# Unused identity products in TensorE's waits of a fused Perceiver layer on eight cores

## The chip, the cores and the metric

One Trainium2 chip, all eight of its cores (two dies of four). Every core runs the same program on its own four of the 32 sequences, and no core talks to another. The metric is the device time in microseconds of the slowest core, from the start of the program to its end.

## The reference

The layer is three residual blocks, one after the other, on x (32 sequences of 64 tokens, width 256):

```python
x = x + xattn(layernorm(x), ctx)   # 16 query heads of 128, 4 key/value heads; keys: 128 context rows and the own 64 tokens (causal)
x = x + scan(layernorm(x))         # h = exp(dt*A)*h + dt*B*x ; y = sum_n h*C + D*x, 16 states for each of 256 channels
x = x + ffn(layernorm(x))          # self-attention of 16 heads of 128 (causal), then a mixture of 16 experts, 6 chosen, and a shared one
```

Cross-attention normalises q and k with their root mean square and rotates them by rope:

```python
q = rms_norm(x @ wq, q_norm_w); k = rms_norm(x @ wk, k_norm_w); k_ctx = rms_norm(ctx @ wk_ctx, k_norm_w)
q = q * cos + rotate_half(q) * sin; k = k * cos + rotate_half(k) * sin
out = softmax(q @ concat(k_ctx, k).T / sqrt(128) + mask) @ concat(v_ctx, v) @ wo
```

## The kernel before, in words

A core holds its 256 tokens as two tiles of 128 partitions. A float32 product is made of three fp32r products of high and low halves (`product`, L126): the weights' high half is rounded by ScalarE (`Weights.round`, L110), the low half is their difference, made by VectorE or GpSimd (`Weights.rest`, L115). The weights come in pieces of 512 KB through SyncE's queue into a ring of 12 slots.

The program is four blocks (cross-attention, scan, self-attention, experts), each with one hand-written instruction list for each engine. All engines meet between two blocks. Within a block they wait for each other by counting semaphores, and each engine takes its list strictly in the order written. TensorE's list is the one touched here.

**Cross-attention** runs 8 steps s = 0..7, one for each pair of key/value group and token tile (`XA_ORDER`). `run(s)` on TensorE is, in order: `project_q(s + 2)` (L126), `p_turn(s, 0)` (L852: transposes of the probabilities of the first batch half, which GpSimd has scaled, L729), `project_context(s + 2)`, `p_turn(s, 1)` (the second half, scaled by ScalarE, L470), `q_turn(s + 1)` (L823), `values(s, 0)` (L862, L863), `k_turn(s + 1)` (L830, L832), `values(s, 1)`, `project_kv(s + 2)`, `scores(s + 1)` (L843, L844), and the output projection into `xa_ACC` (L126). In steps 6 and 7 nothing is left to project, so the three projections fall out and the two `p_turn` stand side by side. In their place step 6 has the transposes of the first scan tile (`first.turn`, L201) and, at its end, `first.project` (L214, L217), step 7 has `first.expand` (L240). After step 7 comes `first.turn_u` (L267).

Ahead of step 0 stands a prologue: three identity products, `x_turn(0)` (L759), five identity products, `first_query` (L802), `first_context` (L815, which waits for weight piece 1: its high half from ScalarE for 8 products, then its low half from GpSimd for 4), `project_kv(0)`, `project_q(1)` and so on.

**The scan** runs 16 batches q of four states. TensorE's loop makes the input of batch q + 2 (L1098), spreads C for q + 1 (`spread_c`, L1107) and adds the finished batch q - 2 into the output bank (`add_up`, L1114). Its tail is `add_up(14)` and `add_up(15)`; VectorE makes their operands (L1037), then adds the whole output bank to X (L1059), and the block ends. Self-attention's block begins with six identity products on TensorE.

`keep_warm` (L130 to L134) issues n products of the identity with itself, float32, 128x128, into a PSUM bank that nobody reads. Each shows as two records of the profile.

Of the kernel before, what the change touches and what calls it, by code (L numbers as in the profile page):

```python
# [34 lines left out]
HI, LO = 0, 1  # L35
# [94 lines left out]
def keep_warm(pe, bank, ident, n):  # L130


    for _ in range(n):
        pe.matmul(bank[:, 0:P], ident[:], ident[:], start=True, stop=True)  # L134
# [7 lines left out]
def refill(pe, use, *read):  # L142

    bank, before = use
    for sems in read:
        if before:
            pe.wait_ge(sems[bank], before)
    return bank
# [144 lines left out]
XA_STEPS = len(XA_ORDER)  # L293
# [12 lines left out]
def cross_attention(nc, X, xd, d, w, tables, first):  # L306
# [6 lines left out]
    with ExitStack() as ctx:  # L313
        k = Kit(nc, ctx, "xa")
        sb, sem, sems = k.sb, k.sem, k.sems
        ident, ident_r, mask_r = tables["ident"], tables["ident_r"], tables["xmask_r"]
# [23 lines left out]
        S = [k.ps(f"S{b}", [P, 2, KEYS]) for b in range(2)]  # L340
# [413 lines left out]
        def _(pe):  # L754
# [11 lines left out]
            def project_q(s):  # L766
                g, t = step(s)
                bank = refill(pe, j_use["q", s], J_act, J_dve)
                pe.wait_ge(*w.ready(piece["q", g]))
                for c in range(KD):  # L770
                    mm = product(pe, J[bank][:, :], lambda a: XT[:, a, c, t * P:(t + 1) * P], lambda a: wq(a, g, c), c == 0, c == KD - 1)
                mm.then_inc(J_full[bank], 1)

            def project_context(s):
                g, t = step(s)
                bank = refill(pe, j_use["ctx", s], J_act, J_dve)
                pe.wait_ge(*w.ready(piece["kv", g]))
                pe.wait_ge(ct_full, t + 1)
                for b in range(2):
                    at = (2 * t + b) * CTX  # L780
                    for c in range(KD):
                        mm = product(pe, J[bank][:, b * 256:(b + 1) * 256], lambda a: CT[:, a, c, at:at + CTX],
                                     lambda a: wkv(a, g, c, 1), c == 0, c == KD - 1)
                mm.then_inc(J_full[bank], 1)
# [21 lines left out]
            def first_context():  # L806

                bank = refill(pe, j_use["ctx", 0], J_act, J_dve)
                for (a, b), part in (((HI, HI), (ct_hi, 1)), ((LO, HI), (ct_full, 1)), ((HI, LO), w.ready(piece["kv", 0]))):
                    pe.wait_ge(*part)  # L810
                    if b == HI:
                        pe.wait_ge(w.rounded, piece["kv", 0] + 1)
                    for batch in range(2):
                        for c in range(KD):
                            mm = pe.matmul(J[bank][:, batch * 256:(batch + 1) * 256], CT[:, a, c, batch * CTX:(batch + 1) * CTX], wkv(b, 0, c, 1),  # L815
                                           start=(a, b, batch, c) == (HI, HI, 0, 0), stop=(a, b) == (HI, LO) and c == KD - 1, skip_group_check=True)
                mm.then_inc(J_full[bank], 1)
# [29 lines left out]
            def p_turn(s, b):  # L847
                pe.wait_ge(pr_full[b], s + 1)
                bank = refill(pe, t_use["p", s, b], T_read)
                for part, col in ((0, CKEY[b].start), (1, (0, LEN)[b])):  # L850
                    for pair in range(2):
                        mm = pe.transpose(T[bank][:, part * 256 + pair * P:part * 256 + (pair + 1) * P],  # L852
                                          PR[b][:, pair, col:col + P], ident[:])
                mm.then_inc(T_full[bank], 1)
# [10 lines left out]
            def run(s):  # L865
                g, t = step(s)
                if s + 2 < XA_STEPS:
                    project_q(s + 2)
                p_turn(s, 0)
                if s + 2 < XA_STEPS:  # L870
                    project_context(s + 2)
                p_turn(s, 1)
                if s + 1 < XA_STEPS:
                    q_turn(s + 1)
                if s == TILE0_LAST + 2:
                    first.expand(pe, scan_banks[0])
                values(s, 0)
                if s + 1 < XA_STEPS:
                    k_turn(s + 1)
                if s == TILE0_LAST + 1:  # L880
                    refill(pe, j_use["scan0"], J_act, J_dve)
                    first.turn(pe, scan_banks[0])
                values(s, 1)
                if s + 2 < XA_STEPS:
                    project_kv(s + 2)
                if s + 1 < XA_STEPS:
                    scores(s + 1)
                if s == TILE0_LAST + 1:
                    pe.wait_ge(x_full, 1)
                pe.wait_ge(*w.ready(piece["o", g]))  # L890
                for passes, parts in ((EARLY, ot_hi), (LATE, ot_full)):
                    pe.wait_ge(parts, s + 1)
                    for h in range(REP):

                        mm = product(pe, ACC[:, t, :], lambda a: OT[:, a, h, :], lambda a: wo(a, g, h),
                                     s == 0 and h == 0, g == NG - 1 and h == REP - 1, passes, skip_group_check=True)
                mm.then_inc(wo_done, 1)
                if s == TILE0_LAST + 1:
                    refill(pe, j_use["scan1"], J_act, J_dve)
                    first.project(pe, scan_banks[1])  # L900
# [1 line left out]
            pe.wait_ge(tables["ident_in"], 16)  # L902
            keep_warm(pe, S[0].rearrange("p a n -> p (a n)"), ident, 3)
            x_turn(0)
            keep_warm(pe, S[0].rearrange("p a n -> p (a n)"), ident, 5)
            first_query()
            first_context()
            project_kv(0)
            project_q(1)
# [38 lines left out]
def selective_scan(nc, X, w, tables, first):  # L948
# [9 lines left out]
    Q = NT * PER_TILE  # L958
# [3 lines left out]
    with ExitStack() as ctx:  # L962
# [120 lines left out]
        @block.tensor  # L1083
        def _(pe):
            def skip(t):

                pe.wait_ge(inputs[t].xf_full, 1)
                for j in range(KD):

                    pe.matmul(Y[:, t, j, :], inputs[t].XF[:, j, :], diag[:, j, :], start=t == 0 and j == 0, stop=False, skip_group_check=True)  # L1090

            def make_input(q):

                t, half, _ = batch(q)
                pe.wait_ge(b_diagonal, q // KD + 1)
                if q >= BB_RING:
                    pe.wait_ge(state_full, q - BB_RING + 1)
                pe.matmul(BX[q % BB_RING][:, :], inputs[t].UT[:, half, :], on_diagonal[q // KD][:], start=True, stop=True).then_inc(bx_full, 1)  # L1098

            def spread_c(q):  # L1100
                t, _, states = batch(q)
                if q % PER_TILE == 0:
                    pe.wait_ge(inputs[t].bc_full, 1)
                if q >= 2:
                    pe.wait_ge(cy_full, q - 1)
                for m, n in enumerate(states):
                    mm = pe.matmul(CB[q % 2][:, m, :], SEL[:, DSTATE + n, :], inputs[t].BC[:, :], start=True, stop=True)  # L1107
                mm.then_inc(cb_full, 1)

            def add_up(q):  # L1110
                t, half, _ = batch(q)
                pe.wait_ge(*sums_ready(q))
                for m in range(2):
                    mm = pe.matmul(Y[:, t, half, :], cs[q % RING][:, m, :], ident[:], start=False,  # L1114
                                   stop=q % PER_TILE >= PER_TILE - KD and m == 1, skip_group_check=True)
                mm.then_inc(y_full, 1)

            pe.wait_ge(tables["converted_in"], 16 * len(CONVERTED_TABLES))
            pe.wait_ge(tables["diag_full"], 1)
            pe.wait_ge(first.xf_full, 2)  # L1120
            for q in range(2):
                make_input(q)
            for q in range(2):
                spread_c(q)
            skip(0)
            for q in range(Q):
                if q + 2 < Q:
                    if q + 2 == PER_TILE:
                        pe.wait_ge(second.xf_full, 2)
                    make_input(q + 2)  # L1130
                if 2 <= q + 1 < Q:
                    spread_c(q + 1)
                if q >= 2:
                    add_up(q - 2)
                if q == 0:
                    second.turn(pe, M[0])
                if q == 1:
                    second.project(pe, M[1])
                if q == 3:
                    second.expand(pe, M[0])  # L1140
                    skip(1)
                if q == 5:
                    second.turn_u(pe, M[1])
            for q in (Q - 2, Q - 1):
                add_up(q)


def self_attention(nc, X, X2, d, w, tables):
# [635 lines left out]
```

## Time and profile before

| | |
|---|---|
| time, three runs | 294.89, 307.92 and 308.4 us, median 307.92 us |
| the profiled execution's own time | 295.53 us |
| its span, slowest core (core 5) | 293.2 us |
| spans of cores 0 to 7 | 292.6, 291.2, 292.1, 291.9, 290.4, 293.2, 292.2, 292.0 us |
| TensorE busy on core 5 | 263.4 us, 90% of the span |
| VectorE, ScalarE, GpSimd busy | 178.4, 178.4, 151.7 us |

The page is of core 5, and other cores' rows say so. A row of the timeline has start, length, engine, line, operation, output and inputs, the count of records, and in brackets the engine's idle time before it with what ended it. PEclk is the granted clock of TensorE as a share of full speed: 1.00 is 2.4 GHz and 0.50 is 1.2 GHz.

### The profile page before, as it was taken

How to read it: one execution, taken by the hardware profiler on the slowest of the kernel's cores; microseconds unless marked ns; L12 is line 12 of the kernel's file. 1: busy time of each engine (PE TensorE's matmuls, PEld its weight loads, DVE VectorE, ACT ScalarE, POOL GpSimd, SP SyncE). 2: the span in 40 equal slices, each digit the busy share in tenths (PEclk: the TensorE clock that was granted, in tenths of full speed). 3: DMA queues.
4: the chain of work that ended last, by engine and by line, in shares of the span. 5: the costliest groups of instructions: out<-in, count | busy, mean ns of one | idle time of the engine just before them, and what ended most of it. 6: DMA issues, size and time to landing. Idle time of an engine off the chain costs nothing. (4 is left out here: it accounts for less than half of the span.)

```text
span 293.2 us, 5510 instructions; the slowest of 8 cores (290.4 to 293.2 us)
## 1 busy us (share of the span) xinstructions
PE 263.4 (90%) x1900; PEld 238.6 (81%) x1900; DVE 178.4 (61%) x415; ACT 178.4 (61%) x563; POOL 151.7 (52%) x161
## 2 busy tenths in 40 slices
PE   4777999899999696999888999999998899999995
PEld 3566889789888594656577999999997799999994
DVE  2678467476477556999953443455434547767762
ACT  1576986978978575789113555665454566655631
POOL 3296469855755543676300578666654044433342
PEclk9959999999999799999959999999999999999999
DMA  5998673440253021100000204332126135563001
GB/s 141 299 336 295 110 200 94 116 158 2 72 178 111 0 73 29 46 2 0 0 2 0 72 2 148 125 110 77 52 88 225 45 103 168 165 171 99 2 0 36
DMA packets 9882, 28.95 MB, mean 99 GB/s; under 512 B 1184, under 2 KB 2592, under 8 KB 9632
## 3 DMA queue, kind: packets, MB, share of 16 engines
q1 hardware_dynamic: 9024, 26.16, 28.1%
q0 software_dynamic: 688, 2.39, 3.5%
q8 instruction: 15, 0.25, 0.4%
q14 instruction: 11, 0.09, 0.1%
q10 hardware_dynamic: 144, 0.07, 0.1%
HBM read 29.13 MB, written 0.26 MB: 100 GB/s over the span
## 5 line engine op out<-in xcount | busy, mean ns | idle before, releaser
L115 POOL TENSOR_TENSOR w_low<-w_raw,w_high 128x1024 fp32r<-128x1024 f32 (+1 forms) x24 | 53.7, 2240 | 7.3 <-ACT w_high L110 6.2
L110 ACT ACTIVATE w_high<-w_raw 128x1024 fp32r<-128x1024 f32 (+1 forms) x53 | 50.1, 948 | 7.7 <-DMA w_raw<-w_attn_dram 7.7
L1609 POOL TENSOR_TENSOR me_HH<-me_hw,me_HH 128x256 fp32r<-128x256 f32 x25 | 22.2, 888 | 37.4 <-ACT me_HH L1513 37.2
L115 DVE TENSOR_TENSOR w_low<-w_raw,w_high 128x768 fp32r<-128x768 f32 (+1 forms) x29 | 31.9, 1101 | 4.0 <-ACT w_high L110 4.0
L1348 POOL TENSOR_TENSOR sa_PR<-sa_PR,sa_rinv 128x256 f32<-128x256 f32 x16 | 9.8, 613 | 30.9 <-DVE sa_rinv L1290 30.9
L126 PE MATMUL sa_J<-sa_HT,w_high 128*128 128x256 f32 x128 | 24.9, 292 | 0.9 <-DVE sa_HT L1313 0.9
L126 PE MATMUL me_ACC<-w_high,me_HH 128*128 128x256 f32 x100 | 22.5, 288 | 0.2
L1513 ACT ACTIVATE me_HH<-me_hw 128x256 fp32r<-128x256 f32 x25 | 10.4, 418 | 19.0 <-DVE me_hw L1582 18.7
L126 PE MATMUL xa_J<-w_high,xa_XT 128*128 128x256 f32 (+1 forms) x60 | 19.7, 380 | 1.5 <-DVE xa_XT L554 0.9
L126 PEld LDWEIGHTS sa_J<-sa_HT,w_high 128*128 128x128 f32 x128 | 19.7, 191 | 1.1 <-DVE sa_HT L1313 1.1
L1229 ACT ACTIVATE sa_PR<-sa_S,sa_nmax 128x128 f32<-128x128 f32 x32 | 11.5, 363 | 14.1 <-DVE sa_nmax L1285 14.1
L1044 DVE TENSOR_TENSOR_SCAN ss_state<-ss_decay,ss_BX 128x512 f32<-128x512 f32 x16 | 19.4, 1210 | 0.7 <-PE ss_BX L1098 0.7
L126 PE MATMUL me_G<-me_HT,w_high 128*128 128x256 f32 x100 | 19.2, 284 | 0.3 <-issue 0.3
L1007 ACT ACTIVATE ss_decay<-si_dt,A 128x126 f32<-128x126 f32 x64 | 19.1, 386 | 0.3 <-PEq L313 0.3
L126 PE MATMUL me_U<-me_HT,w_high 128*128 128x256 f32 x100 | 19.1, 283 | 0.0
L1582 DVE TENSOR_TENSOR me_hw<-me_C,me_hu 128x256 f32<-128x256 f32 x22 | 9.3, 425 | 15.5 <-PE me_C L1638 15.4
L126 PE MATMUL sa_J<-sa_HT,w_low 128*128 128x256 f32 x64 | 18.1, 283 | 0.0
L126 PEld LDWEIGHTS me_ACC<-w_high,me_HH 128*128 128x128 f32 x100 | 17.2, 191 | 0.9 <-POOL me_HH L1609 0.4
L709 POOL TENSOR_TENSOR xa_qn<-xa_t,xa_rs 128x512 f32<-128x512 f32 (+1 forms) x16 | 15.7, 984 | 4.2 <-ACT xa_rs L436 2.5
L464 ACT ACTIVATE xa_PR<-xa_S,xa_nmax 128x192 f32<-128x192 f32 x32 | 13.0, 421 | 7.6 <-DVE xa_nmax L601 7.6
L1285 DVE TENSOR_REDUCE sa_nmax<-sa_S 128x2 f32<-128x256 f32 x16 | 6.8, 425 | 17.5 <-PE sa_S L1380 17.5
L1261 ACT ACTIVATE sa_OT<-sa_PO 128x256 fp32r<-128x256 f32 x16 | 6.2, 385 | 16.6 <-PE sa_PO L1426 16.6
(261 smaller groups left out, 864.0 us busy)
## 6 DMA issues: line engine op xcount, KB each, us to landing
w_raw<-w_attn_dram SPq DMA_DIRECT2D x28, 512.0 KB, 5.9
w_raw<-w_moe_dram SPq DMA_DIRECT2D x25, 384.0 KB, 3.2
sel_e<-sel_e_dram POOLq DMA_DIRECT2D x1, 1408.0 KB, 8.4
sel_bc<-sel_bc_dram POOLq DMA_DIRECT2D x1, 768.0 KB, 11.0
xa_ctx_raw<-ctxT_dram SPq DMA_DIRECT2D x2, 256.0 KB, 9.0
plain<-plain_dram SPq DMA_DIRECT2D x1, 324.0 KB, 17.3
X<-x_dram SPq DMA_DIRECT2D x2, 128.0 KB, 7.0
xa_tab<-rope_norm_dram SPq DMA_DIRECT2D x1, 256.0 KB, 8.3
```

Source lines behind the costliest of these rows:

```text
L110: act.activation(self.part(HI, j), self.raw(j), ACT.Copy).then_inc(self.rounded, 1)
L115: engine.tensor_tensor(self.part(LO, j), self.raw(j), self.part(HI, j), ALU.subtract).then_inc(self.ready(j)[0], 1)
L126: last = pe.matmul(out, lhs(a), rhs(b), start=start and (a, b) == THREE[0], stop=stop and (a, b) == THREE[-1], **kw)
L464: act.activation(PR[b][:, pair, :], S[b][:, pair, :], ACT.Exp, bias=nmax[b][:, pair:pair + 1], accum_out=rsum[b][:, pair:pair + 1]).then_i ...
L709: return pool.tensor_tensor(qn[s % 2][:, heads, :], t1[s % 2][:, heads, :], rs[s % 2][:, heads, None].broadcast_to([P, heads.stop - heads. ...
L1007: last = act.activation(decay[q % DECAY_RING][:, m, :, 1:], inputs[t].dt[:, half, :].rearrange("p (b l) -> p b l", l=LEN)[:, :, 1:], ACT.E ...
L1044: dve.tensor_tensor_scan(state[q % RING][:].rearrange("p m t -> p (m t)"), decay[q % DECAY_RING][:].rearrange("p m b l -> p (m b l)"), BX[ ...
L1229: last = act.activation(PR[h % 2][:, t, :], S[h % 2][:, t * P:(t + 1) * P], ACT.Exp, bias=nmax[h % 2][:, t:t + 1], accum_out=rsum[h % 2][: ...
L1348: pool.tensor_tensor(PR[h % 2][:], PR[h % 2][:], rinv[h % 2][:, :, None].broadcast_to([P, NT, P]), ALU.mult).then_inc(pr_full, 1)
L1513: act.activation(HH[i % 2][:, HI], hw[i % 2][:], ACT.Copy).then_inc(hh_hi, 1)
L1582: dve.tensor_tensor(hw[i % 2][:], C[c_bank(i)][:, 0:TOKENS], hu[i % 2][:], ALU.mult).then_inc(hw_full, 1)
L1609: pool.tensor_tensor(HH[i % 2][:, LO], hw[i % 2][:], HH[i % 2][:, HI], ALU.subtract).then_inc(hh_full, 1)
```

## The change

It adds calls of `keep_warm` at nine places of TensorE's list, and nothing else; the lists of the other engines stay as they are.

```diff
@@ first_context
                 for (a, b), part in (((HI, HI), (ct_hi, 1)), ((LO, HI), (ct_full, 1)), ((HI, LO), w.ready(piece["kv", 0]))):
+                    if (a, b) == (HI, LO):
+                        keep_warm(pe, S[0].rearrange("p a n -> p (a n)"), ident, 3)
                     pe.wait_ge(*part)
@@ run(s) of cross-attention
                 if s + 2 < XA_STEPS:
                     project_q(s + 2)
+                else:
+                    if s == XA_STEPS - 2:
+                        refill(pe, j_use["scan0"], J_act, J_dve)
+                    keep_warm(pe, scan_banks[0], ident, 7)
                 p_turn(s, 0)
                 if s + 2 < XA_STEPS:
                     project_context(s + 2)
+                else:
+                    keep_warm(pe, scan_banks[0], ident, 3)
                 p_turn(s, 1)
@@ prologue of cross-attention
             x_turn(0)
-            keep_warm(pe, S[0].rearrange("p a n -> p (a n)"), ident, 5)
+            keep_warm(pe, S[0].rearrange("p a n -> p (a n)"), ident, 8)
             first_query()
+            keep_warm(pe, S[0].rearrange("p a n -> p (a n)"), ident, 10)
             first_context()
@@ TensorE's loop of the scan
                 if q >= 2:
                     add_up(q - 2)
+                if q >= Q - 2:
+                    keep_warm(pe, M[0], ident, 4)
@@
             for q in (Q - 2, Q - 1):
                 add_up(q)
+                keep_warm(pe, M[0], ident, (3, 5)[q % 2])
```

How TensorE's list stands in step 7 of cross-attention. Before, from the end of `first.project` on:

```order
L214 MATMUL xa_J<-si_XF,plain 32x128 x2
L217 MATMUL xa_J<-plain,si_XF 128x16 x2
L852 MATMUL xa_T<-ident,xa_PR 128x128 x8
L240 MATMUL xa_J<-si_DL,plain 128x128 x2
L862 MATMUL xa_PO<-xa_PT,xa_VC 128x256
```

And now:

```order
L214 MATMUL xa_J<-si_XF,plain 32x128 x2
L217 MATMUL xa_J<-plain,si_XF 128x16 x2
L134 MATMUL xa_J<-ident 128x128 x7
L854 MATMUL xa_T<-ident,xa_PR 128x128 x4
L134 MATMUL xa_J<-ident 128x128 x3
L854 MATMUL xa_T<-ident,xa_PR 128x128 x4
L240 MATMUL xa_J<-si_DL,plain 128x128 x2
L864 MATMUL xa_PO<-xa_PT,xa_VC 128x256
```

Ten identity products now stand ahead of and between the two `p_turn` (now L854), and `first.expand` and `values` come after all ten.

How TensorE's list stands at the scan's end, from the last `spread_c` (now L1116) and `add_up` (now L1123) to the next block. Before:

```order
L1107 MATMUL ss_CB<-si_BC,sel_bc 128x128 x4
L1114 MATMUL ss_Y<-ident,ss_cs 128x128 x8
L962 UNCONDITIONAL_BRANCH
L1352 UNCONDITIONAL_BRANCH
L134 MATMUL sa_S<-ident 128x128 x6
```

And now:

```order
L1116 MATMUL ss_CB<-si_BC,sel_bc 128x128 x4
L1123 MATMUL ss_Y<-ident,ss_cs 128x128 x2
L134 MATMUL ss_M<-ident 128x128 x4
L1123 MATMUL ss_Y<-ident,ss_cs 128x128 x2
L134 MATMUL ss_M<-ident 128x128 x4
L1123 MATMUL ss_Y<-ident,ss_cs 128x128 x2
L134 MATMUL ss_M<-ident 128x128 x3
L1123 MATMUL ss_Y<-ident,ss_cs 128x128 x2
L134 MATMUL ss_M<-ident 128x128 x5
L971 UNCONDITIONAL_BRANCH
```

Eleven products stand between the four `add_up` of batches 12 to 15, and five behind the last of them, ahead of the block's end.

## Rows read from the trace of the kernel before

**Rows 1.** All cores: span and mean granted clock, two of the eight.

```profile
core 4: 290.4 us, clock 0.988
core 5: 293.2 us, clock 0.971
```

**Rows 2.** Windows, TensorE, core 5: window, length, busy (count), PEclk, DMA share, GB/s.

```profile
14.00:20.00 6.00, 4.97 (x18) 0.50 1.04 345
99.00:102.00 3.00, 3.00 (x11) 0.51 0.00 0
147.00:153.00 6.00, 4.97 (x22) 0.50 0.01 3
154.00:293.00 139.00, 130.95 (x1087) 1.00 0.28 89
```

**Rows 3.** Timeline, core 5, the prologue.

```profile
6.46 2.34 PE L134 MATMUL xa_S<-ident 128*128 128x128 f32 x10
10.48 0.63 PE L802 MATMUL xa_J<-w_high,xa_XT 128*128 128x512 f32 x2
11.80 0.69 DVE L562 TENSOR_TENSOR xa_t<-xa_J,xa_cosw 128x512 f32<-128x512 f32 x1
13.06 2.36 POOL L115 TENSOR_TENSOR w_low<-w_raw,w_high 128x1024 fp32r<-128x1024 f32 x1 [6.18 <-ACT w_high L110]
13.12 1.54 PE L815 MATMUL xa_J<-w_high,xa_CT 128*128 128x256 f32 x8 [2.02 <-ACT w_high L110]
15.47 1.22 PE L815 MATMUL xa_J<-w_low,xa_CT 128*128 128x256 f32 x4 [0.81 <-POOL w_low L115]
29.98 0.60 PE L852 MATMUL xa_T<-ident,xa_PR 128*128 128x128 f32 x4
```

**Rows 4.** Timeline, core 3, the same place.

```profile
12.88 2.37 POOL L115 TENSOR_TENSOR w_low<-w_raw,w_high 128x1024 fp32r<-128x1024 f32 x1 [6.04 <-ACT w_high L110]
28.82 0.61 PE L852 MATMUL xa_T<-ident,xa_PR 128*128 128x128 f32 x4
```

**Rows 5.** Timeline, core 5, steps 6 and 7 of cross-attention.

```profile
96.73 1.39 PE L852 MATMUL xa_T<-ident,xa_PR 128*128 128x128 f32 x8 [1.90 <-POOL xa_PR L729]
98.98 1.02 PE L823 MATMUL xa_T<-ident,xa_qn 128*128 128x128 f32 x4 [0.86 <-ACT xa_PT L489]
108.12 1.07 PE L852 MATMUL xa_T<-ident,xa_PR 128*128 128x128 f32 x8
112.21 0.36 PE L126 MATMUL xa_ACC<-w_high,xa_OT 128*128 128x256 f32 x1 [0.78 <-ACT xa_OT L501]
```

**Rows 6.** Timeline, core 4, steps 6 and 7.

```profile
96.22 1.39 PE L852 MATMUL xa_T<-ident,xa_PR 128*128 128x128 f32 x8 [1.89 <-POOL xa_PR L729]
100.66 0.41 PE L201 MATMUL xa_J<-ident,si_xn 128*128 128x128 f32 x2 [0.37 <-DVE si_xn L196]
106.50 1.07 PE L852 MATMUL xa_T<-ident,xa_PR 128*128 128x128 f32 x8
```

**Rows 7.** Timeline, core 5, from the scan's last additions into self-attention.

```profile
146.76 2.29 PE L1114 MATMUL ss_Y<-ident,ss_cs 128*128 128x128 f32 x8 [0.65 <-DVE ss_cs L1037]
155.67 0.50 PE L126 MATMUL sa_J<-sa_HT,w_high 128*128 128x256 f32 x2 [0.95 <-DVE sa_HT L1313]
```

**Rows 8.** Timeline, core 1, the same place.

```profile
144.19 1.28 PE L1114 MATMUL ss_Y<-ident,ss_cs 128*128 128x128 f32 x8
146.12 0.71 PE L1114 MATMUL ss_Y<-ident,ss_cs 128*128 128x128 f32 x4 [0.65 <-DVE ss_cs L1037]
147.18 0.71 PE L1114 MATMUL ss_Y<-ident,ss_cs 128*128 128x128 f32 x4 [0.35 <-DVE ss_cs L1037]
147.93 0.69 DVE L1059 TENSOR_TENSOR X<-ss_Y,X 128x512 f32<-128x512 f32 x1 [0.81 <-PE ss_Y L1114]
148.93 1.58 PE L134 MATMUL sa_S<-ident 128*128 128x128 f32 x12 [1.03 <-PEq L962]
153.69 0.51 PE L126 MATMUL sa_J<-sa_HT,w_high 128*128 128x256 f32 x2 [0.94 <-DVE sa_HT L1313]
```

## The prediction

> **What bounds the kernel now.** I read the spans and clocks of the cores first. All eight run the same program, and the lowest mean clock, 0.971, goes with the longest span, 293.2 us, the highest, 0.988, with the shortest, 290.4 us [rows 1]. Then the windows of TensorE on core 5 by time: it is at 0.50, the level of 1.2 GHz, in three stretches (14 to 20, 99 to 102, 147 to 153 us) and at 1.00 in the longest one, 154 to 293 us, where it is busy 130.95 of 139 us [rows 2]. So the last half is TensorE's own work at full clock and nothing in the change touches it; what can be had lies in the three low stretches. Then the timeline around each: what TensorE did before its clock fell. Ahead of the first it had waited 2.02 us and then 0.81 us [rows 3], ahead of the second 1.90 and 0.86 us [rows 5], ahead of the third 0.65 us [rows 7] after shorter waits in the scan. The added products stand in or near these waits. Since each stage hands its delay on to the next through TensorE's list, I price every addition in that list and every low stretch by how much later the next stage starts.
>
> **One product.** Twelve records, six products, last 1.58 us at 1.00 [rows 8]; less 0.17 us for the tail of the last one (my estimate from the four transposes of 0.60 us, 0.11 us each, [rows 3]) that is 0.235 us each. At the lower level ten records, five products, last 2.34 us [rows 3], less 0.2: 0.43 us each.
>
> **The prologue** gets 3 products more before `first_query`, 10 behind it and 3 before the low-half products. First: the eight products start at 6.46 as now and, at 0.43 us, hand over at about 9.9, 1.3 us later than the five do. The last `first_query` products end now at 11.11 (10.48 + 0.63), and VectorE, which reads them, comes to them only at 11.80 [rows 3]. On core 5 the clock rises while they run, so the six products that follow take 0.22 us each instead of partly 0.43, and they end near 11.6: the cover holds and the cost is 0. If the clock were still low they would end at 12.6, 0.8 us beyond the cover. Second: ten products at 0.235 us run from 11.4 to 13.75, and `first_context` could have begun at 13.12, so it starts 0.6 us late. It pays that back: its eight high-half products then end near 14.7, three idle ones near 15.4, and the low half comes from GpSimd at 15.42 (13.06 + 2.36) [rows 3], which is what the rest waits for. Cost 0. What is won is the clock after that. Core 3 shows it: there the clock fell only after `project_kv(0)`, and from the start of the same GpSimd instruction to step 0's first transposes it takes 15.94 us (28.82 - 12.88), core 5 takes 16.92 us (29.98 - 13.06) [rows 3, 4]. **Gain 1.0 us**, bounds 0 (the clock falls as before) and 1.4 us (no low stretch at all, my allowance for the part that core 3 still ran slowly). Per-core: core 3 itself gains nothing here.
>
> **Step 6** gets 7 products ahead of its first `p_turn` and 3 ahead of its second. The first seven, 1.65 us, fit into the wait of 1.90 us: cost 0. The second `p_turn` waits for nothing but 0.3 us inside the run of eight transposes (1.39 us for eight, against 1.07 us in step 7 where they never wait [rows 5]), so 0.70 us of products in a gap of 0.32 us makes it 0.4 us late. Its reader is VectorE's copy, and behind that in VectorE's list stands the normalised scan tile for which TensorE waits 0.37 us on core 4, at full clock [rows 6]: that wait grows by the same 0.4. `q_turn(7)` has cover, it waits 0.86 us for ScalarE. **Cost 0.4 us.** The gain: from step 6's first transposes to step 7's it takes 11.39 us on core 5 (108.12 - 96.73, [rows 5]) and 10.28 us on core 4, whose clock stayed up (106.50 - 96.22, [rows 6]). **Gain 1.1 us**; bound below 0.
>
> **Step 7** gets the same ten products, but there is no wait for them to fill. The eight transposes follow `first.project` at 108.12 without a wait, and last 1.07 us, back to back [rows 5]; the clock is at 1.00. Ten products at 0.235 us put `first.expand` and both `values` 2.35 us later. The wait of 0.78 us that follows is for ScalarE's copy of what `values` has made [rows 5], so it moves along and absorbs nothing, and so do the steps from `first.expand` to the scan's input. **Cost 2.35 us**, bounds 1.2 us (if half were hidden by a chain that I don't see) and 4.3 us (at the lower level).
>
> **The scan's end** gets 4 + 4 + 3 + 5. The records of core 1 at full clock [rows 8]: `add_up(12)` and `(13)` are one piece of 1.28 us from 144.19, `(14)` starts at 146.12, `(15)` at 147.18. Now: (12) 144.19 to 144.64, four products to 145.58, (13) to 146.03, four products to 146.97: `add_up(14)` is 0.85 us late. Three products more, and (15) starts at 148.12, **0.94 us late**, and VectorE's last addition with it. The five behind it end at 149.9. VectorE ends at 148.87 + 0.69 = 149.56, and the next block begins 0.31 us after VectorE's end (148.93 - 148.62): if all engines must arrive, TensorE is now last by **0.35 us**. Together 1.3 us; bounds 0.9 (the five cost nothing) and 4.0 us (at the lower level 16 products take 6.9 us, and the gaps there hold 2.8 us now: 1.0 ahead of `add_up(14)`, 0.6 ahead of `(15)`, 1.2 up to the next block). The gain is the third low stretch: from `add_up(14)` to self-attention's first product core 5 takes 8.91 us (155.67 - 146.76, [rows 7]), core 1, not slowed, 7.57 us (153.69 - 146.12, [rows 8]). **Gain 1.3 us** on core 5, nothing on cores that never fell there.
>
> **The sum.** On core 5: -1.0 + 0.4 - 1.1 + 2.35 + 1.3 - 1.3 = +0.65 us. But the time is that of the slowest core, and the gains differ from core to core while the costs are common: 0.4 + 2.35 + 1.3 = 4.05. Core 4 has only the prologue's fall to win: 290.4 + 4.05 - 1.0 = 293.45 us. Cores like core 1, with the first two falls, get 4.05 - 2.1 = +1.95, so core 2 at 292.1 us goes to about 294.05. The slowest is then near 294.0, +0.8 on 293.2. On the profiled execution's 295.53 us that makes **296.3 us**. The median shown is 307.92 us, 12.4 us above the profiled execution; one of the three runs, 294.89, lies near it and two lie at 308. My sum is made against 295.53.
>
> **The rivals.** *Falls gone, products hidden.* If step 7's chain to the scan has slack on ScalarE or VectorE that the idle times don't show, half of its 2.35 us and the scan's 0.35 us go: 296.3 - 1.2 - 0.35 = 294.8, with the prologue's 1.4 instead of 1.0 us 294.4 us. Against it: TensorE is busy without a break there. *Slower: the clock falls in spite of the products.* The three falls come at different places on different cores, core 4 having one and core 5 three, so on eight cores it is enough that one still falls. Place: steps 6 and 7, where the gaps after the change are still 0.5 us and more. Its price is that nothing is given back: all costs, 4.05 us, on core 5's 293.2 us: 299.6 us, and if the scan's sixteen products also meet the lower level, 2.7 us more: 302.3 us. It decides from the point at which the gains (3.4 us on core 5) are less than the 4.05 us of products. *The high level.* The same program was timed at 294.89 and at 308 us, and the profile doesn't tell which level a new median will show; if it is the upper, 307.92 + 0.8 = 308.7 us. A busier TensorE on all eight cores could also bring it about, a price of 12.4 us. In the trace all cores are busy at once from 154 to 293 us, and the granted clock there is 1.00 [rows 2]. The Trainium skill, TensorE: Matmul & The Clock Gate, section "Seeing it yourself", says that once three cores of a die run dense matmuls a current limit takes the die to 13/16 of its clock; this trace does not show it, in the busiest stretch of the program.
>
> **How the numbers follow.** The forecast, costs and gains nearly cancelling, has 0.42. Hidden products: 0.08. The clock that still falls: 0.18, of which 0.05 reaches 2% above. The upper level: 0.32. The forecast's own range is 294.3 to 299 us. The range over all cases is 294 to 309 us: the lower edge from the second case, the upper from the fourth. Compared like with like, the level drops out. Faster by over 2% (under 289.6 us) would take twice the 3.4 us of gains at no cost: 0.02. Slower by over 2% (over 301.4 us): 0.07, the lower-level products, and some for a busier chip. 2% is about what a measurement of this kernel can tell from no change. Within it: 0.91.
>
> **What would show it.** In the changed profile: in the prologue PEclk at 1.00 from 14 to 20 us and step 0's first transposes 15.9 us after GpSimd's instruction at 13; in step 6 a gap under 0.3 us before the first transposes, PEclk at 1.00 through 99 to 102, 10.7 us to step 7's (10.28 + 0.4), plus 1.65 for the seven products that stand ahead of them: 12.3; from step 7's `first.project` to the scan's first product 2.35 us more than now; `add_up(15)` 0.94 us later behind the last `spread_c`; mean clocks of 0.99 and more on all cores. I am wrong if step 7's ten products do not move `first.expand`, if a core still shows 0.50 after 14 us, or if the last five move nothing.

## The result, and the profile after

The changed kernel takes **295.73 us** (median of 22 runs, 295.01 to 322.03); the kernel before, timed beside it on the same chip, 307.44 us (22 runs, 294.15 to 309.56). Twelve of those 22 runs lie some 13 us higher, and one of the changed kernel's lies 26 us higher, with a granted clock of 0.83 to 0.91 on cores 4 to 7 where the other four cores had 0.997 or more; the comparison leaves these thirteen out. The ratio of like runs is **1.0025, 95% interval 1.0015 to 1.0035**: no change by the 2% measure, and slower by a quarter of a per cent, 0.7 us. The profiled execution took 295.40 us (before 295.53).

Spans and clocks of four of the eight cores, changed kernel, beside [rows 1]:

```profile
core 0: 292.6 us, clock 1.000
core 4: 292.1 us, clock 0.998
core 5: 292.4 us, clock 0.997
core 7: 293.6 us, clock 1.000
```

And a line of the page, which is of core 7 (the granted clock in 40 slices, a 9 is 90% or more):

```profile
PEclk9999999999999999999999999999999999999999
```

In this execution the clock stays up on every core, 0.997 to 1.000 where it was 0.971 to 0.988, and yet the slowest core's span went from 293.2 to 293.6 us. Core 4, which had the highest clock before, went from 290.4 to 292.1 us. So the low stretches are gone and something as large has taken their place. (Over the other twenty executions that are compared, the mean clock of a core fell under 0.99 twice, to 0.987 and 0.988; each time that core was the slowest of its execution, and these two took longest, 296.59 and 296.49 us.) The three windows of core 5 in which TensorE stood at 0.50 [rows 2], at their new places, and the long one behind them (window, length, busy (count), clock, DMA share, GB/s):

```profile
12.00:20.00 8.00, 5.67 (x37) 1.00 0.98 314
97.00:100.00 3.00, 2.35 (x15) 1.00 0.00 0
145.00:151.00 6.00, 5.70 (x52) 1.00 0.00 0
155.00:290.00 135.00, 130.07 (x1080) 1.00 0.30 90
```

**Steps 6 and 7**, timeline of TensorE, core 5, changed kernel (start, length, instruction, idle time before with what ended it), beside [rows 5, 6]:

```profile
92.97 1.72 PE L134 MATMUL xa_J<-ident 128*128 128x128 f32 x14
95.02 0.66 PE L854 MATMUL xa_T<-ident,xa_PR 128*128 128x128 f32 x4 [0.33 <-POOL xa_PR L729]
95.51 0.83 PE L134 MATMUL xa_J<-ident 128*128 128x128 f32 x6
96.18 0.60 PE L854 MATMUL xa_T<-ident,xa_PR 128*128 128x128 f32 x4
97.28 0.63 PE L825 MATMUL xa_T<-ident,xa_qn 128*128 128x128 f32 x4 [0.49 <-ACT xa_PT L489]
99.47 0.41 PE L201 MATMUL xa_J<-ident,si_xn 128*128 128x128 f32 x2 [0.37 <-DVE si_xn L196]
...
105.31 1.81 PE L134 MATMUL xa_J<-ident 128*128 128x128 f32 x14
106.95 0.60 PE L854 MATMUL xa_T<-ident,xa_PR 128*128 128x128 f32 x4
107.39 0.83 PE L134 MATMUL xa_J<-ident 128*128 128x128 f32 x6
108.06 0.60 PE L854 MATMUL xa_T<-ident,xa_PR 128*128 128x128 f32 x4
108.50 0.61 PE L240 MATMUL xa_J<-si_DL,plain 128*128 128x128 f32 x4
```

In step 6 the first seven products fill the wait of 1.90 us down to 0.33, the next three cut the 0.86 us to 0.49, and the wait for `si_xn` is 0.37 us, as it was at full clock [rows 6]. From step 6's first transposes to where step 7's could start it is 105.31 - 95.02 = 10.29 us; core 4 took 10.28 us before. In step 7 nothing waits, and all ten products stand in line: 1.64 us ahead of the first transposes, 0.67 us between the two halves.

**The scan's end**, TensorE and VectorE's last addition, core 5, changed kernel, beside [rows 7, 8]:

```profile
144.00 0.40 PE L1116 MATMUL ss_CB<-si_BC,sel_bc 96*128 96x128 bf16 x4 [0.81 <-DVE ss_cy L1041]
144.23 0.66 PE L1123 MATMUL ss_Y<-ident,ss_cs 128*128 128x128 f32 x4
146.96 0.61 PE L1123 MATMUL ss_Y<-ident,ss_cs 128*128 128x128 f32 x4
147.41 0.83 PE L134 MATMUL ss_M<-ident 128*128 128x128 f32 x6
148.08 0.61 PE L1123 MATMUL ss_Y<-ident,ss_cs 128*128 128x128 f32 x4
148.53 1.28 PE L134 MATMUL ss_M<-ident 128*128 128x128 f32 x10
148.73 0.69 DVE L1068 TENSOR_TENSOR X<-ss_Y,X 128x512 f32<-128x512 f32 x1 [1.56 <-PE ss_Y L1123]
150.10 1.58 PE L134 MATMUL sa_S<-ident 128*128 128x128 f32 x12 [0.30 <-PEq L971]
154.87 0.39 PE L126 MATMUL sa_J<-sa_HT,w_high 128*128 128x256 f32 x1 [0.95 <-DVE sa_HT L1325]
```

No `add_up` waits for its operand any more: the products run past the moments at which the operands are ready. From the last `spread_c` to self-attention's first product it is 10.87 us. And the last five products hold the block's end: TensorE ends at 149.81, VectorE at 149.42, and the next block's first product on TensorE stands at 150.10, 0.30 us behind TensorE's end by the row's bracket.

I cut each core's time into stages by seven points, the start of GpSimd's `Weights.rest` at 11 to 13 us and six of TensorE's list. Means over the eight cores of one profiled execution, in us, of the two kernels and of the runs told below:

| kernel | prologue to step 0 | steps 0 to 6 | step 6 to 7 | step 7 to scan | scan | last `spread_c` to self-attention |
|---|---|---|---|---|---|---|
| before | 16.82 | 66.73 | 11.46 (10.28 to 12.68) | 7.71 | 28.83 | 10.03 (9.73 to 11.07) |
| changed | 16.23 | 66.72 | 11.93 | 8.22 | 28.83 | 10.87 |
| changed, again | 16.63 | 66.74 | 11.93 | 8.21 | 28.83 | 10.88 |
| without step 7's | 16.66 | 66.74 | 10.28 | 7.65 | 28.83 | 10.87 |
| without the scan end's | 16.12 | 66.73 | 11.92 | 8.22 | 28.83 | 10.06 (9.73 to 11.07) |
| step 7's alone | 16.67 | 66.73 | 13.35 (12.10 to 14.30) | 8.25 | 28.83 | 10.27 |
| step 6's alone | 16.96 | 66.71 | 10.29 | 7.65 | 28.83 | 10.03 |
| prologue's alone | 16.44 | 66.72 | 10.98 | 7.67 | 28.83 | 10.18 |
| fitted | 16.14 | 66.73 | 10.28 | 7.65 | 28.83 | 9.74 |

The stages that hold no added product in any version agree to 0.03 us, so the others can be read to a tenth, the prologue's to its spread. Changed less before: -0.59, +0.47, +0.51, +0.84, together +1.2 us on the mean core. The mean span grew by less in these two executions (291.95 to 292.66 us), mostly because GpSimd's instruction, from which the table counts, came 0.35 us earlier (12.61 to 12.26 us). Over more executions, the changed kernel again and the kernel before beside it have mean spans of 292.6 and 291.0 us, +1.5 us, while the median time rose by 0.6 us. The time is that of the slowest of eight cores, and falls that differ from core to core lengthen the slowest more than the mean; that this is the whole difference is not shown.

### The profile page after: what moved, and what is told of

It is laid out like the page before. It is cut to its first block and busy times, and to the rows that moved or that the text cites. A ratio compares the mean times of both kernels' runs of the same rounds, so it can differ in the third digit from the quotient of the medians.

```text
span 293.1 us, 5719 instructions; the slowest of 8 cores (291.5 to 293.6 us)
## 1 busy us (share of the span) xinstructions
PE 266.7 (91%) x2004; PEld 243.9 (83%) x2004; DVE 177.2 (60%) x415; ACT 178.3 (61%) x563; POOL 151.7 (52%) x161
## 5 line engine op out<-in xcount | busy, mean ns | idle before, releaser
L126 PE MATMUL xa_J<-w_high,xa_XT 128*128 128x256 f32 (+1 forms) x60 | 18.3, 357 | 2.1 <-DVE xa_XT L554 0.9
```

The costliest lines, as they stand in the source:

```text
L126: last = pe.matmul(out, lhs(a), rhs(b), start=start and (a, b) == THREE[0], stop=stop and (a, b) == THREE[-1], **kw)
```

## The experiments

Each run's ratio is to the kernel before timed beside it. The runs came in three sets (step 7, the scan's end and the fitted version; the forced orders; the last four), and their kernels before took 294.76, 294.34 and 294.76 us, so ratios of different sets that differ by 0.002 are not told apart. All ratios below are within 2% of 1, which is no change by the 2% measure; they are read by their 95% intervals.

The theory: the falls are gone, and what they gave back is spent by products that stand where TensorE has no wait (step 7, the scan's end). Its rivals: the products are hidden and the time goes elsewhere; or the clock needs every one of them.

**Step 7's ten products taken away.**

```diff
-                else:
-                    if s == XA_STEPS - 2:
-                        refill(pe, j_use["scan0"], J_act, J_dve)
+                elif s == XA_STEPS - 2:
+                    refill(pe, j_use["scan0"], J_act, J_dve)
                     keep_warm(pe, scan_banks[0], ident, 7)
...
```

> The changed kernel without its ten identity products in step 7 of cross-attention; all others stay. My theory: they stand on TensorE's path, 2.3 us of pure delay (in the changed kernel's trace 1.64 us for the seven and 0.67 us for the three), so the span falls by 2.3 us and the ratio to the kernel before from 1.0025 to about 0.995, with the granted clock still at 1.00 through steps 6 and 7, since it stood at 1.00 there in the kernel before without them. Rival: they hold the clock up behind step 6, and without them it falls on some cores in step 7 or at the start of the scan; then at most 1 us is won, ratio 0.999 or more, and a stretch at 0.50 stands between 103 and 118 us.

Measured: 293.49 us, ratio **0.9948** (0.9928 to 0.9967); all clocks 0.997 or more. The stage up to step 7 and the one behind it shrink by 1.65 and 0.57 us, together 2.2 us; the ratio is 0.0077 below the changed kernel's, 2.3 us. These ten guard nothing: without them no core's mean clock is under 0.997 in the profiled execution.

**The scan end's sixteen taken away.**

```diff
-                if q >= Q - 2:
-                    keep_warm(pe, M[0], ident, 4)
...
-                keep_warm(pe, M[0], ident, (3, 5)[q % 2])
```

> The changed kernel without its sixteen identity products at the scan's end. My theory: they delay the block's end by 1.1 us on every core (6.10 us from the last spread of C to self-attention's first identity product, against 4.97 us on core 1 before) and give back at most 1.3 us on the cores whose clock would fall. The slowest core is one that falls in some executions: span between 0.3 and 1.1 us shorter than the changed kernel's, ratio 0.999 to 1.0015, and 0.50 seen around 147 us on one to three cores. Rival: the falls cost more than the products, then the ratio is over 1.003.

Measured: 295.22 us, ratio 1.0021 (0.9999 to 1.0044), a little above what I expected and not to be told from the changed kernel. Spans and clocks of two cores, and the window of core 1 around its fall:

```profile
core 1: 293.0 us, clock 0.988
core 7: 290.8 us, clock 1.000
```

```profile
144.00:155.00 11.00, 8.43 (x44) 0.69 0.00 0
```

Core 1 falls and is now the slowest: 11.07 us for the last stage instead of 9.73. Three of eight cores fell, by 0.6 to 1.3 us, and five stood at 9.73. Here the products are wanted, but the changed kernel's sixteen cost every core 1.14 us to save the fallen ones up to 1.3.

**Step 7's ten added to the kernel before, alone.**

```diff
+                if s == XA_STEPS - 1:
+                    keep_warm(pe, scan_banks[0], ident, 7)
                 p_turn(s, 0)
...
+                if s == XA_STEPS - 1:
+                    keep_warm(pe, scan_banks[0], ident, 3)
                 p_turn(s, 1)
```

> The kernel before with the ten identity products of step 7 alone added. My theory: 2.3 us of delay with nothing given back, ratio 1.008, and from step 7's end of the first projection to its expansion 3.2 us instead of 0.9. Rival: ScalarE's or VectorE's chain to the scan hides part of it, ratio 1.004 or less.

Measured: 297.25 us, ratio **1.0075** (1.005 to 1.0101), 2.2 us. Added or removed, they weigh the same, so there is no slack in the chain from step 7 to the scan. This run also shows that they come too late for the fall that they stand beside. Core 4, timeline and windows:

```profile
96.02 1.39 PE L852 MATMUL xa_T<-ident,xa_PR 128*128 128x128 f32 x8 [1.89 <-POOL xa_PR L729]
108.68 1.81 PE L134 MATMUL xa_J<-ident 128*128 128x128 f32 x14
```

```profile
94.00:97.00 3.00, 1.03 (x8) 1.00 0.02 8
97.00:102.00 5.00, 4.13 (x18) 0.54 0.00 0
```

The fall comes after step 6's wait of 1.89 us, 11 us ahead of the products.

**A fitted version: products only where TensorE waits.** Step 7's are gone, the scan's end gets nine instead of sixteen, sized to its gaps.

```diff
-                if q >= Q - 2:
+                if q == Q - 1:
                     keep_warm(pe, M[0], ident, 4)
...
                 add_up(q)
-                keep_warm(pe, M[0], ident, (3, 5)[q % 2])
+                keep_warm(pe, M[0], ident, (2, 3)[q % 2])
...
```

> The changed kernel without step 7's ten products, and at the scan's end only 4, 2 and 3 instead of 4, 4, 3 and 5: 4 behind the addition of batch 13, 2 behind 14, 3 behind 15, so that they fit into the gaps of 1.0, 0.6 and 1.2 us that the kernel before has there. My theory: the clock stays at 1.00 on all cores and the block's end is not later than in the kernel before; 2.3 + 1.1 us less than the changed kernel, ratio 0.991. Rival: with nine products instead of sixteen the clock falls at the scan's end on some cores again, ratio 0.994 to 0.996.

Measured: 292.15 us, ratio **0.9905** (0.9887 to 0.9922), spans 288.5 to 289.7 us. The scan's end, core 5:

```profile
141.19 1.28 PE L1122 MATMUL ss_Y<-ident,ss_cs 128*128 128x128 f32 x8
142.30 1.06 PE L134 MATMUL ss_M<-ident 128*128 128x128 f32 x8
143.19 0.64 PE L1122 MATMUL ss_Y<-ident,ss_cs 128*128 128x128 f32 x4
144.18 0.71 PE L1122 MATMUL ss_Y<-ident,ss_cs 128*128 128x128 f32 x4
144.73 0.83 PE L134 MATMUL ss_M<-ident 128*128 128x128 f32 x6
145.92 1.58 PE L134 MATMUL sa_S<-ident 128*128 128x128 f32 x12 [0.36 <-PEq L970]
```

`add_up(15)` comes 144.18 - 140.95 = 3.23 us after the last `spread_c`, as before (147.18 - 143.96 = 3.22 on core 1), and the stage takes 9.74 us on every core, the value of a core that never fell. Nine products keep the clock up as well as sixteen and cost nothing. The kernel that lacks only step 7's products took 293.49 us in the same set of runs, so the fitting of the scan's end gives 1.34 us of the gain.

**The prologue: who comes first, VectorE or GpSimd?** Here the mean gain was 0.6 us, between 0 and 1.2 by core, where I had said 1.0. Two kinds of cores stand in the changed kernel's trace. Core 4, then core 5:

```profile
12.17 2.37 POOL L115 TENSOR_TENSOR w_low<-w_raw,w_high 128x1024 fp32r<-128x1024 f32 x1 [5.50 <-ACT w_high L110]
16.99 1.04 ACT L110 ACTIVATE w_high<-w_raw 128x1024 fp32r<-128x1024 f32 x1
18.27 1.19 DVE L115 TENSOR_TENSOR w_low<-w_raw,w_high 128x1024 fp32r<-128x1024 f32 x1
18.50 1.65 POOL L709 TENSOR_TENSOR xa_qn<-xa_t,xa_rs 128x384 f32<-128x384 f32 x1
```

```profile
11.52 2.39 POOL L115 TENSOR_TENSOR w_low<-w_raw,w_high 128x1024 fp32r<-128x1024 f32 x1 [5.33 <-ACT w_high L110]
12.75 1.06 ACT L110 ACTIVATE w_high<-w_raw 128x1024 fp32r<-128x1024 f32 x1 [1.31 <-DMA w_raw<-w_attn_dram]
16.92 1.04 ACT L110 ACTIVATE w_high<-w_raw 128x1024 fp32r<-128x1024 f32 x1
17.95 0.83 POOL L709 TENSOR_TENSOR xa_qn<-xa_t,xa_rs 128x384 f32<-128x384 f32 x1
18.20 1.65 DVE L115 TENSOR_TENSOR w_low<-w_raw,w_high 128x1024 fp32r<-128x1024 f32 x1
18.73 1.17 POOL L698 TENSOR_TENSOR xa_rstd<-xa_mv,xa_lneps 128x1 f32<-128x1 f32 x1
```

Both at clock 1.00. On core 4 step 0 begins 15.72 us after GpSimd's instruction, on core 5 16.75 us. On core 4 VectorE's subtraction begins first and takes 1.19 us; on core 5 GpSimd's scaling is first, the subtraction takes 1.65 us. So I formed the theory that this order is worth the whole 1.0 us, and forced it: GpSimd waits for VectorE's subtraction of weight piece 3,

```diff
                 def norms(s):
...
+                    if s == 0:
+                        pool.wait_ge(*w.ready(3))
                     scaled(slice(4, 7))
```

> The changed kernel, in which GpSimd waits, before it scales step 0's keys (L709, 384 wide), until VectorE has made weight piece 3's low half (L115). What it tests: in the changed kernel's trace all cores have the clock at 1.00 in the prologue, and yet from GpSimd's piece 1 to step 0's first transposes it is 15.7 us on cores 1, 4 and 6, on which VectorE's L115 started first (1.19 us long), and 16.7 us on cores 0, 2, 5 and 7, on which GpSimd's L709 started first (L115 then 1.65 to 1.79 us, and GpSimd's 1-wide addition behind it 1.17 us). My theory: this order is worth 1.0 us and the clock only 0.25 us. Then all cores have 15.7 to 15.9 us here and the ratio is 0.999 to 1.000. Rival: the added wait costs what the order gains, since GpSimd's chain to the keys is as long; then 16.7 us stays and the ratio is 1.0025 or more.

and in the other direction, VectorE waits until GpSimd has scaled:

```diff
+            dve.wait_ge(qn_full, 2)
             w.rest(dve, 3)
```

> The changed kernel with the opposite order forced: VectorE waits, before it makes piece 3's low half, until GpSimd has scaled step 0's keys. My theory: all cores have 16.7 us or a little more from GpSimd's piece 1 to step 0's first transposes, also those that had 15.7; the slowest core already had that order, so the ratio is 1.003 to 1.005. Rival (the clock or the arrival of the weights makes the difference between the cores, and not the order): some cores keep 15.7 us.

Measured: vector first 295.56 us, ratio 1.0049 (1.0026 to 1.0071); GpSimd first 296.08 us, 1.0062 (1.0043 to 1.0081). With GpSimd first seven cores stand at 16.84 to 16.87 us and one at 17.51, as that theory said. With VectorE first they stand at 15.73 to 16.77 us, mean 16.19 against 16.23 and 16.63 of the changed kernel unforced, and the time does not gain. The theory fell: the order alone does not give 15.7 us. The same edit added to the fitted version, and to the kernel before:

> The version that fits: no products in step 7, nine (4, 2, 3) at the scan's end, and VectorE first in the prologue. If the parts add up, it is 0.9905 for the fitted products and 0.7 to 1.0 us less for the order: ratio 0.987 to 0.989. Rival: in the fitted version most of the cores that set the time had VectorE first by themselves, then nothing is added, 0.990.

> The kernel before, without any added product, with VectorE first in the prologue. It parts the order from the clock: the clock still falls there. My theory: 15.9 us from GpSimd's piece 1 to step 0's first transposes on all cores, as on core 3 of the kernel before, and 0.9 us less, ratio 0.996 to 0.998. Rival: with the clock low TensorE is what sets this stretch, and the ratio is 0.999 to 1.001.

Measured: 291.78 us, ratio 0.9927 (0.9901 to 0.9954), no better than the fitted version without it; and 294.26 us, 1.0003 (0.9986 to 1.0019). With the order forced, GpSimd stands and waits where VectorE is late. In the unforced kernels it takes 9.6 us from VectorE's start to step 0 with VectorE first (9.8 on two cores) and 9.9 to 10.3 with GpSimd first: the order itself is worth 0.3 to 0.7 us. The rest is when VectorE can start, which ScalarE's rounding of piece 3 sets: 4.82 us after GpSimd's instruction on core 4 (16.99 - 12.17), 5.40 on core 5 (16.92 - 11.52), whose piece 2 was rounded at 12.75, 1.2 us after GpSimd's start instead of the 0.3 us on core 4, because its transfer came then. In the kernel before it is 5.79 us on core 5, with the low clock, and 4.82 on core 3. The same moment sets the order: in the profiled executions of the ten kernels in which nothing forces it, VectorE is first on all 31 cores on which that rounding starts at most 5.07 us after GpSimd's instruction, and GpSimd on all 49 on which it starts at 5.10 us or later. Why the forced order, which shortens this stretch on the late cores, gave nothing to the time is open.

**The prologue's products alone, and step 6's alone; the changed kernel again.** The prologue's 8, 10 and 3 added to the kernel before; then only the `refill`, the 7 and the 3 for `s == XA_STEPS - 2`. The third kernel is the changed one, in the same set of runs.

> The kernel before with the prologue's products alone (8, 10 and 3). My first theory, the sum's, was a gain of 1.0 us. The one that the traces so far leave: with the clock at 1.00 in the prologue, ScalarE's list sets the time, by the latest of three: GpSimd's piece 1 + 4.8 us, the arrival of piece 2 + 4.2 us, or the low half's products on TensorE + 2.4 us, which the idle products themselves can push back. From piece 1 to step 0 it is then 15.7 to 16.8 us, 16.2 on average, against 16.8 on average before: gain 0.6 us, ratio 0.997 to 0.999. The later clock falls stay (steps 6 and 7, the scan's end). Rival: no gain at all on the slowest core, 1.000.

> The kernel before with step 6's ten products alone (7 and 3). Theory: they lie in waits and cost 0, not the 0.4 us of the sum, and hold the clock, so that all cores take 10.3 us from step 6's first transposes to step 7's, where they took 10.3 to 12.7 before, 11.4 on average. Ratio 0.995 to 0.997. Rival: what they save is passed on to a core that falls at the scan's end more often, ratio 0.999.

> The changed kernel once more, unaltered, as the common measure of this group, since the ratios of the two groups before differ by about 0.002 with nothing in the kernels to explain it. Expected: 1.0025 to 1.006. If it is near 1.005, the 1.0049 of the kernel with VectorE first was no loss against the changed kernel.

Measured: prologue 294.48 us, ratio 0.9991 (0.9977 to 1.0005); step 6 293.36 us, **0.9954** (0.9938 to 0.997); changed 295.36 us, 1.0029 (1.0016 to 1.0042). Step 6's stage stands at 10.28 to 10.30 us on all cores. The prologue's part is small, and its interval takes in no change at all.

**The fitted version with five products instead of ten ahead of `first_context`.** On core 0 of the changed kernel the ten end late: GpSimd began at 11.89, the weights were there, and the high half started 1.25 us later, the low half 2.88 us after GpSimd instead of 2.42.

```profile
10.99 2.39 PE L134 MATMUL xa_S<-ident 128*128 128x128 f32 x20
13.14 1.21 PE L817 MATMUL xa_J<-w_high,xa_CT 128*128 128x256 f32 x8
14.77 0.72 PE L817 MATMUL xa_J<-w_low,xa_CT 128*128 128x256 f32 x4
```

> The fitted version (no products in step 7, 4, 2 and 3 at the scan's end) with five instead of ten products between first_query and first_context. In the changed kernel's trace the ten made first_context 1.3 us late on core 0, and the low half's products 0.5 us late against GpSimd's weights. Theory: with five that delay is gone (low half 2.4 us after the start of GpSimd's piece 1 on all cores), and the clock stays at 1.00; since the slowest cores are those with late weights, where the ten cost nothing, the time is the fitted version's, 3.4 us below the changed kernel's of this group, within 0.3 us. Rival: with five the clock falls again in the prologue on some cores, 0.5 to 1 us more than the fitted version.

Measured: 291.99 us, ratio **0.9907** (0.9889 to 0.9925). On core 0 of this run the same three:

```profile
10.12 1.28 PE L134 MATMUL xa_S<-ident 128*128 128x128 f32 x10
12.10 1.19 PE L817 MATMUL xa_J<-w_high,xa_CT 128*128 128x256 f32 x8 [0.69 <-ACT w_high L110]
14.46 0.74 PE L817 MATMUL xa_J<-w_low,xa_CT 128*128 128x256 f32 x4 [0.51 <-POOL w_low L115]
```

The delay is gone and the waits are back, the clock of the profiled execution stays at 0.998 or more, six of eight cores stand under 16.0 us, and the time is that of the fitted version.

## Why the prediction was right or wrong

**The step that failed: the base, and the prologue's gain.** 296.3 us was predicted, 295.73 came, inside the range. But the kernel before was shown with a median of 307.92 us, and 296.3 set beside that is a gain of 3.8%. No term of the sum brings those 12.4 us: the sum itself, on the profiled execution's 295.53 us, is +0.8 us (1.0027), a small loss. The runs show a small loss, 1.0025, against the ten runs of the kernel before near 295 us. So the number went the wrong way against the median that it was given beside, and the case of 308.7 us (0.32) did not come; the prediction named no cause for the gap between the two bases, and none is shown here. For the sum, the base of 295.53 was the right one. What was mis-sized in it is the prologue's gain, 1.0 us where the runs show 0.2 to 0.6 on the mean core and 0.17 on core 5, and step 6's cost, 0.4 us where it was 0.

**The close sum is in part luck.** For core 5 it said +0.65 us. From GpSimd's instruction to self-attention's first product core 5 took 0.74 us more (143.35 against 142.61 us), but by other terms: the prologue gave back 0.17 us instead of 1.0, steps 6 and 7 cost 1.1 us net instead of 1.65, and the scan's end gained 0.20 us net instead of 0. Its span fell all the same, by 0.8 us, because GpSimd's instruction came at 11.52 us instead of 13.06, which the sum has no term for.

**Products in series, step 7: right.** 2.35 us predicted; `first.expand` stands 2.28 us later (108.50 - 105.31 = 3.19 us after the point where `first.project` hands over, against 0.91 us in the fitted version, 105.39 - 104.48) and the scan's first product 2.2 us. The runs with them removed and with them alone say 2.3 and 2.2 us. The rival "products hidden" is refuted by both.

**Step 6's cost, 0.4 us: wrong.** It was 0. I read the run of eight transposes (1.39 us) as holding a wait of 0.32 us, let the three products use it up and carried the rest to VectorE's copy and the scan's tile. The delay is there: the second transposes start 1.16 us behind the first (96.18 - 95.02), where the run of eight had them at about 0.79 (1.39 less the 0.60 of a run of four). But the wait for `si_xn` did not grow, 0.37 us as before; the delay stops in the 0.86 us wait ahead of `q_turn(7)`, now 0.49, and the stage is 10.29 us. Its gain was right on core 5 (1.1 us, 11.39 to 10.29), and by core it went from 0 to 2.4 us.

**The scan's end, 1.3 us: mechanism right, size 1.14.** `add_up(15)` is late by 0.86 us, not 0.94 (148.08 - 144.00 = 4.08 against 3.22), and VectorE's last addition by 0.76 (148.73 - 144.00 = 4.73 against 147.93 - 143.96 = 3.97). The last five cost 0.37 us, as said: the next block's first product stands 0.68 us behind VectorE's end (150.10 - 149.42), against 0.31 before. That the block's end waits for idle products was right. The gain there is 1.34 us on core 5 (11.07 to 9.73) and was right too, and absent on the five cores that had not fallen there.

**The prologue's gain, 1.0 us: wrong.** I took core 3's 15.94 us as what the clock alone gives on any core. On core 3 ScalarE's rounding came at 4.82 us, and VectorE was ahead of GpSimd with it. The clock removes one of three things that can be latest there. The others are the arrival of weight piece 2 and, on cores like 0, the ten added products themselves, which I had costed at nothing because I priced them by core 5, where the weights came latest of all (13.06 us). On core 6 of the changed kernel again they put the low half 4.03 us after GpSimd's instruction instead of 2.42, and step 0 at 17.62 us, later than on any core in the profile of the kernel before (17.32 at most). The seven profiled kernels with the prologue's products have 27 of 56 cores under 16.0 us, the three without them 4 of 24; the rest stands near 16.7 to 17. The mean gain is 0.2 to 0.6 us, and the run with the prologue alone can't be told from no change.

**Over the kernel**, part by part from the runs: prologue -0.1%, step 6 -0.5%, step 7 +0.75%, and the scan's end near 0 (1.0025 for the changed kernel against 1.0021 without it, which the intervals do not tell apart). The rival in which the clock falls in spite of the products did not come on any core of the profiled executions, and is rare in the others. With all eight cores at work and TensorE of core 5 busy for 130.07 of 135 us, the granted clock is 1.00 in the long stretch. The Trainium skill, TensorE: Matmul & The Clock Gate, section "Seeing it yourself", tells of a current limit at 13/16 of the clock once three cores of a die run dense matmuls; this trace does not agree with it, while the 0.83 on cores 6 and 7 in the run of 322.03 us, of which there is no trace, lies near it.

## What to carry to other kernels

An idle product is free only inside a wait that is longer than it: read the bracket of the row behind the place where it is put, divide by the duration of one (0.235 us here) and put in less, and do so on several cores, since the wait differs from core to core. Judge each place by its own run, since a sum near zero can hold a part that is worth half a per cent and another that costs three quarters; here the version that leaves out the products without a wait is 0.95% faster than the kernel before and 1.2% faster than the changed one. And where a row of another core stands for "without the fall", see first what else could have been latest on your core. Last, state the base of a forecast together with it: a sum made on one run says nothing against a median that lies 12 us higher.

## What the runs showed of the hardware

- Products that only partly fill a wait keep the clock up. In the fitted version waits of 0.3 to 1.0 us remain around them and no core of the profiled execution is under 0.997, while before, waits of 1.9 and 0.9 us close together preceded a fall on seven of eight cores.
- The falls are not the same from run to run, nor from kernel to kernel with the same list there: with the prologue's products alone, four of eight cores kept 10.27 to 10.35 us in step 6's stage. Step 6's stage with no products there: 10.28 to 12.68 us in one execution of the kernel before, and with step 7's products behind it up to 14.30 - 1.64 = 12.66.
- VectorE and GpSimd slow each other unequally by order. VectorE's subtraction of 128x1024 takes 1.19 us when it begins first and 1.50 to 1.86 when it begins second; GpSimd's scaling of 128x384 takes 1.65 to 1.89 us when second and 0.83 when first, and an addition of 128x1 that then meets the subtraction takes 1.17 instead of 0.18 us.
- A block's end waits for idle products as for any other: the next block starts 0.30 us behind the last of them.
